# Attention probabilities of one head in four turned by DMA as two f16 parts, in a four-layer graph kernel

### What is the reference?

```python
# layer 0
scores = jnp.einsum('bihd,bjhd->bhij', Q, K) / jnp.sqrt(jnp.float32(hd))
soul_bias = a[:, :, None] + c[:, None, :] + b_g
scores = scores + (soul_bias + jnp.log(adjacency + EPS))[:, None, :, :]
attn = jax.nn.softmax(scores, axis=-1)
out = jnp.einsum('bhij,bjhd->bihd', attn, V).reshape(B, N, D)
return out + x
# layer 1: one head, rank-one logits with a mask
masked = q + jnp.swapaxes(k, 2, 1) + (1.0 - adj_mat) * NEG_INF
masked = jnp.where(masked >= 0, masked, LEAKY_SLOPE * masked)
out = jnp.einsum('bnm,bmh->bnh', jax.nn.softmax(masked, axis=-1), feat_proj)
return out + feats
# layer 2: layernorm, attention, feed-forward
weights = jax.nn.softmax(logits + (2.0 * adj - 1.0), axis=-1)
weights = weights * (0.25 + 0.75 * adj)
weights = weights / jnp.maximum(weights.sum(axis=-1, keepdims=True), 1e-06)
hidden = hidden + attended @ Wo + bo
ff = jax.nn.gelu(h2 @ Wf1 + bf1, approximate=False) @ Wf2 + bf2
return hidden + ff
# layer 3: attention, output product, layernorm
logits = logits + jnp.log(jnp.clip(adj, ADJ_MIN, None))[:, None, :, :]
out = out @ Wo.T + bo
return _layer_norm(x + out, gamma, beta)
```

### What does the change do?

In attentions 0 and 2 the units of one head in each group of four (units with u % 4 = 0, 16 of 64), and in attention 1 those in every second group (8 of 64), are no longer turned by PE. Pool splits their probabilities into a high and a low f16 part, SP turns each part with one DMA transpose into `pt_parts`, and PE weights them in three f16 products (high-high, high-low, low-high of V and P) in place of one f32 product; Pool splits V as well. DVE adds a constant to the exponent of these units in a small extra instruction, so that their probabilities are 2^15 times as large, with their sums. Buffers, the order of Pool's bias and weight work, of the log steps, and of the transfers that stack Q and K are rearranged. `by_dma`, `split_unit`, `sp_turn_unit` and `weigh_parts` are new.

```diff
+LIFT = 15 * 0.6931471805599453
...
+def by_dma(a, u):
+    return u % 4 == 0 and (a != 1 or u // 8 % 2 == 0)
+DMA_UNITS = [(a, u) for a in range(3) for u in range(UNITS) if by_dma(a, u)]
+DMA_NTH = {key: i + 1 for i, key in enumerate(DMA_UNITS)}
+def dma_home(u):
+    return u // 4 % 2, u // 8 % 2
+def dma_count(a, u):
+    return 16 * sum(dma_home(v) == dma_home(u) for _, v in DMA_UNITS[:DMA_NTH[a, u]])
...
+    low_units = sb("low_units", [P, 8])
+    v_parts = sb("v_parts", [P, 2, NT, 2, HD], F16)
+    late_bytes = staged[:, 1:3, :].rearrange("p i n -> p (i n)")
+    split_p = [home.bitcast(F16).rearrange("p (s n) -> p s n", s=2)
+               for home in (down_bytes[:, N:2 * N], late_bytes, late_bytes)]
+    pt_parts = flat.bitcast(F16).rearrange("p (b u s m q) -> p b u s m q", b=2, u=8, s=2, m=NT)
...
+    def probs_slot(a, u):
+        if u % 8 == 4:
+            return down_bytes[:, 0:N] if a == 0 else spare[:, :]
+        return probs[:, u % PROBS, :]
+    def low_slot(u):
+        at = u % PROBS if u % 8 != 4 else PROBS
+        return low_units[:, at:at + 1]
+    def lift_slot(u):
+        at = PROBS + 1 + u // 4 % 2
+        return low_units[:, at:at + 1]
+    def before_in_slot(u):
+        return u - (8 if u % 4 == 0 else 4)
+    def first_turned(a, u):
+        return u % 8 == (1 if by_dma(a, u // 8 * 8) else 0)
+    def sp_turn_unit(sp, a, u):
+        group, (n, b) = u // 8, dma_home(u)
+        if group >= 2:
+            sp.wait_ge(pe_pv, pvs_before[a] + group - 1)
+        elif u % 8 == 0:
+            sp.wait_ge(pe_turn, turn.filled((a, "V", V_PIECES - 1)))
+            for g, dmas in enumerate(CAT_DMAS):
+                sp.wait_ge(cat_in[g], 16 * (a + 1) * dmas)
+        for part, split in enumerate((p_hi, p_split)):
+            sp.wait_ge(split, DMA_NTH[a, u])
+            sp.dma_start_transpose(pt_parts[:, b, u % 8, part], split_p[a][:, part]).then_inc(turned_in[part][n][b], 16)
...
+    CAT_DMAS = (9, 6, 6)
     SBQ_DONE, KW_DONE, WG_DONE = 5, 5 + DC, 5 + 3 * DC
-    class Stacker:
-
-
-        def __init__(self, sp, layer):
-            self.sp, self.layer = sp, layer
-
-        def move(self, w, g, halves):
-
-            sp = self.sp
-            sp.wait_ge(v_lo, max(dense.lo_done[self.layer, "qk", QK[self.layer].index((g, w, h))] for h in halves))
-            n = slice(halves[0] * HALF, (halves[-1] + 1) * HALF)
-            for r, part in enumerate(PART_ROWS[w]):
-                sp.dma_start((q_cat, k_cat)[w][32 * r:32 * r + 32, HG * g:HG * g + HG, n], parts[:, w, part, g, n]
-                             ).then_inc(cat_in[g if (w, halves) != (0, (1,)) else 1], 16)
-
-    def sp_stack_parts(sp, layer):
-
-        both, stack = (0, 1), Stacker(sp, layer)
-        stack.move(0, 0, (0,))
-        stack.move(1, 0, (0,))
-        stack.move(1, 0, (1,))
-        stack.move(0, 0, (1,))
-        for w in range(2):
-            stack.move(w, 1, both)
+    def sp_stack(sp, layer, w, g, halves):
+        sp.wait_ge(v_lo, max(dense.lo_done[layer, "qk", QK[layer].index((g, w, h))] for h in halves))
+        n = slice(halves[0] * HALF, (halves[-1] + 1) * HALF)
+        for r, part in enumerate(PART_ROWS[w]):
+            sp.dma_start((q_cat, k_cat)[w][32 * r:32 * r + 32, HG * g:HG * g + HG, n], parts[:, w, part, g, n]
+                         ).then_inc(cat_in[2 if (w, halves) == (0, (1,)) else g], 16)
+    def sp_stack_first(sp, layer):
+        for w, half in ((0, 0), (1, 0), (1, 1)):
+            sp_stack(sp, layer, w, 0, (half,))
+        sp_stack(sp, layer, 0, 1, (0,))
+        sp_stack(sp, layer, 1, 1, (0, 1))
+    def sp_stack_rest(sp, layer):
+        for g in range(2):
+            sp_stack(sp, layer, 0, g, (1,))
...
+            for u in range(0, UNITS, 4):
+                sp_turn_unit(sp, 0, u)
+                if u % 8 == 4 and u >= 12:
+                    sp_load_late(sp, LATE_SLOTS + (u - 12) // 8)
+                if u % 16 == 12:
+                    pair_done(0, u // 16)
+            for q, late in enumerate(((11,), (12, 13), (14,), ())):
+                sp.wait_ge(v_low, UNITS + 2 * (q + 1))
+                for i in range(2):
+                    sp_load_adj(sp, NT + 2 * q + 4 + i)
+                for i in late:
+                    sp_load_late(sp, i)
+            sp_stack_first(sp, 2)
+            sp_stack_rest(sp, 2)
+            for u in range(0, UNITS, 4):
+                if by_dma(1, u):
+                    sp_turn_unit(sp, 1, u)
+                if u % 16 == 12:
+                    pair_done(1, u // 16)
+            sp_stack_first(sp, 3)
+            sp_stack_rest(sp, 3)
+            for u in range(0, UNITS, 4):
+                sp_turn_unit(sp, 2, u)
+                if u % 16 == 12 and u < 32:
+                    pair_done(2, u // 16)
...
+            def split_unit(a, u):
+                nth, whole, (hi, lo) = DMA_NTH[a, u], probs_slot(a, u), (split_p[a][:, part] for part in range(2))
+                before = [v for b, v in DMA_UNITS[:nth - 1] if b == a][-1:]
+                pool.wait_ge(a_exp, exps_before[a] + u + 1)
+                for v in before:
+                    n, b = dma_home(v)
+                    pool.wait_ge(turned_in[0][n][b], dma_count(a, v))
+                    pool.wait_ge(p_split, nth - 1)
+                pool.tensor_scalar(hi, whole, 1.0, 0.0, ALU.mult, ALU.add).then_inc(p_hi, 1)
+                for v in before:
+                    n, b = dma_home(v)
+                    pool.wait_ge(turned_in[1][n][b], dma_count(a, v))
+                pool.wait_ge(p_hi, nth)
+                pool.tensor_tensor(lo, whole, hi, ALU.subtract).then_inc(p_split, 1)
+            def split_v(a):
+                heads = v_sb[:, :, :].rearrange("p m (g x) -> p m g x", g=2)[:, :, :, 0:HD]
+                pool.wait_ge(turn_free["dve"], turn.nth[turn.index[(a, "V", V_PIECES - 1)]])
+                pool.tensor_scalar(v_parts[:, 0], heads, 1.0, 0.0, ALU.mult, ALU.add).then_inc(p_v, 1)
+                pool.wait_ge(p_v, 2 * a + 1)
+                pool.tensor_tensor(v_parts[:, 1], heads, v_parts[:, 0], ALU.subtract).then_inc(p_v, 1)
...
+            for n in range(2 * GROUPS):
+                split_unit(0, 4 * n)
+                if n == 0:
+                    split_v(0)
+                if n in (1, 3):
+                    bias(2 + n // 2)
+                if n % 2 == 0 and n >= 2:
+                    split_late(range(n // 2 - 1, n // 2))
+                if n % 2 and n >= 5:
+                    group = (n - 5) // 2
+                    residual(group)
+                    bias(4 + group)
             residual(6)
             bias(NT + 2)
             residual(7)
             for i in range(NT + 3, 2 * NT):
                 bias(i)
+                split_late(range(i - NT + 4, i - NT + 5))
+            split_late(range(12, len(LATE)))
             reciprocal_std(0, 0, 4)
             reciprocal_std(1, 4, 8)
...
+            gate(0)
+            gated(0)
+            gate(1)
+            gated(1)
+            split_unit(1, 0)
+            split_v(1)
+            split_unit(1, 4)
+            gate(2)
+            gated(2)
+            gate(3)
+            gated(3)
             for pair in range(PAIRS):
                 pool.wait_ge(v_normed, 4 * (pair // 2 + 1))
                 add_row(pair, R_BO[1])
-            for i in range(2 * NT + 2, 3 * NT):
-                bias(i)
+            split_unit(1, 16)
+            split_unit(1, 20)
+            gate(4)
+            gated(4)
+            gate(5)
+            gated(5)
+            split_unit(1, 32)
+            gate(6)
+            split_unit(1, 36)
+            gated(6)
+            gate(7)
+            gated(7)
+            split_unit(1, 48)
+            split_unit(1, 52)
...
+                split_unit(2, 4 * n)
+                if n == 0:
+                    split_v(2)
+                if n in (4, 5, 8, 9):
+                    clip(3 * NT + 4 + (4, 5, 8, 9).index(n))
...
+            def weigh_parts(group, m, term):
+                v_part, p_part = TERMS[term]
+                return pe.matmul(bank_o[0:HD, :], v_parts[:, v_part, m, group % 2, :],
+                                 pt_parts[:, group % 2, :, p_part, m, :].rearrange("p (n j) q -> p n j q", n=2)[:, :, 0, :],
+                                 start=(m == 0 and term == 0), stop=(m == NT - 1 and term == 2), skip_group_check=True)
...
+                    if 0 <= u < UNITS and not by_dma(a, u):
                         pe.wait_ge(a_exp, exps_before[a] + u + 1)
-                        turn_probs((a, "P", u), probs[:, u % PROBS, :], u)
+                        turn_probs((a, "P", u), probs_slot(a, u), u)
...
+                            if by_dma(a, 8 * group):
+                                for v in (8 * group, 8 * group + 4):
+                                    n, b = dma_home(v)
+                                    for part in range(2):
+                                        pe.wait_ge(turned_in[part][n][b], dma_count(a, v))
```

(84 more changed lines are left out.)

64 lines of the change are left out of this document (23 added, 41 removed).

### What does the profiler show before the change?

One profiled execution on the slowest core, in us unless ns is written; L12 is line 12 of the kernel. 1 busy time (PEld: TensorE's weight loads), 2 busy tenths in 40 slices (PEclk: granted clock), 3 DMA queues, 4 the chain that ended last, 5 costly groups with the idle time before them and its releaser, 6 DMA issues.

```text
span 584.0 us, 11746 instructions; the slowest of 8 cores (580.7 to 584.0 us)
## 1 busy us (share of the span) xinstructions
PE 548.4 (94%) x4538; PEld 372.9 (64%) x4538; DVE 481.7 (82%) x900; ACT 448.5 (77%) x773; POOL 183.2 (31%) x136
## 2 busy tenths in 40 slices
PE   5979999999998898989999999899998999999994
PEld 3556666666677783656676666546946667667662
DVE  4798999999759986899989999574159998998987
ACT  4489999998735545699989998596158998998970
POOL 1022827263534405964444230220150030300001
PEclk8998999999999898999999999999999999999999
DMA  8994404021102322912010200100068020200002
GB/s 236 199 182 187 132 13 125 21 97 33 74 1 74 142 74 54 147 17 74 1 73 2 71 4 1 73 2 1 1 107 110 1 74 1 73 1 2 2 2 72
DMA packets 16758, 37.33 MB, mean 64 GB/s; under 512 B 1984, under 2 KB 6592, under 8 KB 16448
## 3 DMA queue, kind: packets, MB, share of 16 engines
q1 hardware_dynamic: 16704, 36.59, 24.9%
HBM read 26.10 MB, written 1.05 MB: 46 GB/s over the span
## 4 chain that ended last, share of the span: by engine, by line
PE 63%; DVE 12%; ACT 8%; issue 7%; DMA 6%; SPq 2%; POOL 1%; POOLq 0%; DVEq 0%; ACTq 0%
PE bank_tr L778 25%; PE bank_o L809 15%; PE bank_sc L769 10%; PE bank_sc L435 10%; DMA k_cat<-pt 5%; ACT probs L1049 3%; DVE probs L1171 2%; DVE pt L1225 2%; PE bank_tr L845 2%; DVE probs L1395 2%; SPq L389 2%; DMA pt<-in_x_cols 1%; ACT pt L483 1%; ACT pt L1016 1%; ACT pt L484 1%
## 5 line engine op out<-in xcount | busy, mean ns | idle before, releaser
L1171 DVE CUSTOM_DVE_ANT_0 probs<-bank_sc,ring_adj 128x1024 f32<-128x1024 f32 x192 | 232.9, 1215 | 4.1 <-PE bank_sc L769 4.0
L1049 ACT ACTIVATE probs<-probs,low_units 128x1024 f32<-128x1024 f32 x192 | 220.3, 1147 | 12.0 <-DVE low_units L1171 9.3
L778 PE MATMUL bank_tr<-ident,probs 128*128 128x128 f32 x1600 | 219.2, 277 | 7.3 <-ACT probs L1112 3.3
L778 PEld LDWEIGHTS bank_tr<-ident,probs 128*128 128x128 f32 x1600 | 180.7, 141 | 66.7 <-issue 33.3
L1225 DVE COPY pt<-bank_tr 128x512 f32<-128x512 f32 x192 | 131.9, 687 | 27.8 <-PE bank_tr L778 25.2
L1016 ACT ACTIVATE pt<-bank_tr 128x512 f32<-128x512 f32 x208 | 122.0, 591 | 24.7 <-PE bank_tr L778 23.7
L769 PE MATMUL bank_sc<-k_cat,q_cat 96*128 96x512 f16 x384 | 115.1, 382 | 8.5 <-DMA k_cat<-pt 7.3
L809 PE MATMUL bank_o<-pt,v_sb 128*32 128x256 f32 x1536 | 101.5, 385 | 1.7 <-ACT pt L1016 1.7
L809 PEld LDWEIGHTS bank_o<-pt,v_sb 128*32 128x32 f32 x1536 | 40.9, 109 | 54.2 <-issue 34.8
L769 PEld LDWEIGHTS bank_sc<-k_cat,q_cat 96*128 96x128 f16 x384 | 37.4, 99 | 13.2 <-DMA k_cat<-pt 8.5
L688 POOL TENSOR_TENSOR small<-small,vec 128x4 f32<-128x4 f32 (+1 forms) x7 | 6.9, 981 | 121.9 <-DVE small L1285 121.9
(11 more groups left out here) (112 smaller groups left out, 567.2 us busy)
## 6 DMA issues: line engine op xcount, KB each, us to landing
ring_adj<-in_adj SPq DMA_DIRECT2D x32, 512.0 KB, 4.4
staged<-in_w_late SPq DMA_DIRECT2D x15, 256.0 KB, 2.7
q_cat<-pt SPq DMA_DIRECT2D x18, 128.0 KB, 3.8
k_cat<-pt SPq DMA_DIRECT2D x18, 128.0 KB, 3.8
q_cat<-pt SPq DMA_DIRECT2D x9, 256.0 KB, 8.9
k_cat<-pt SPq DMA_DIRECT2D x9, 256.0 KB, 11.7
rows<-in_rows SPq DMA_DIRECT2D x1, 1152.0 KB, 17.1
x_sb<-in_x_rows SPq DMA_DIRECT2D x1, 1024.0 KB, 12.0
```

The source lines that it names most:

```text
L778: last = pe.transpose(bank_tr[:, turn.bank((*key, i)), q * P:(q + 1) * P], src[:, (4 * i + q) * P:(4 * i + q + 1) * P], ident[:, :])
L1049: act.activation(probs[:, s % PROBS, :], probs[:, s % PROBS, :], ACT.Exp, scale=-1.0, bias=low_units[:, s % PROBS:s % PROBS + 1], accum_ou ...
L1171: dve.tensor_tensor_reduce(probs[:, u % PROBS, :], bank_sc[:, 2 * (u % 2):2 * (u % 2) + 2, :], ring_adj[:, tile % 4, :], -1.0, BIG, ALU.ad ...
```

### How long did it take before?

| | before |
|---|---|
| median of 3 runs | 585.93 us (585.49 to 585.95) |
| profiled execution | 586.06 us, span of the slowest core 584.0 us |
| PE busy | 548.4 us (94% of the span) |
| DVE busy | 481.7 us (82%) |
| ACT busy | 448.5 us (77%) |
| Pool busy | 183.2 us (31%) |
| cores | 580.7 to 584.0 us, mean granted clock 0.983 to 0.993 |
| chain of waits by engine | PE 63%, DVE 12%, ACT 8%, issue 7%, DMA 6% |
| chain by line | transposes of the probabilities (L778) 25%, weighted sums (L809) 15%, scores (L769) 10% |

### What did the forecast say?

PE was taken to bind the attentions, with DVE and ACT about even: 586 us, less 30 for 40 DMA-turned units at 0.75 us, plus about 4 for splits, Pool and tails, gives 560 us, range 547 to 594.

### What happened to the run time?

Run time went up by 1.3%.

The changed kernel takes 593.86 us (median; the kernel before 585.71 us beside it). The ratio is 1.0126, with a 95% interval of 1.009 to 1.0163: it is slower by 8 us. The forecast was 560 us. In some executions of these kernels the cores of one die show a lower granted clock and the time is longer; the times given are medians of the other executions.

What follows compares the result with a forecast made beforehand.

Steps and rivals of the forecast that it cites:

- PE binds, DVE and ACT right behind it, and each unit turned by DMA gives 0.75 us: Attentions: four units need 7.0 us on PE, about 6.9 on DVE and ACT; 0.75 us gained per DMA-turned unit.
- the step from 1.08 us of transposes to 0.75: Attentions: a DMA-turned unit takes 1.08 us of transposes off PE; 0.75 taken as real, since hand-overs cost more.
- the 30 us in the sum: All three attentions: 40 DMA-turned units (16, 8, 16) at 0.75 us each save 30 us.
- Pool's split and the transposes have seven steps, 14 us, before the weighted sum needs them, so they stay hidden: Attentions: Pool's split costs 3.6 us in some 7.3, transposes have about 14 us; both stay hidden.
- About 4 us go to the weight splits pushed into the mask layer, to Pool before the layernorms and to fuller tails: Mask layer, before the layernorms, and tails: these together cost about 4 us against the gain.
- The strongest way to the other side is a transpose that holds the queue 4.5 us or more: DMA queue: two parts at 4.5 us each make four units 9 us, kernel about 622 us; slower overall 0.20.
- The three f16 products cost nothing beside the f32 ones: Weighted sum on PE: three f16 products replace one f32 product beside three others of the group, given nothing.

### Why was the prediction wrong?

It forecast 560 us, 26 less than before; the kernel takes 593.9, 8 more. The main cause is the start of the attentions. The first DMA transposes come late there, and Pool, DVE and PE wait for them in a chain. In three stretches that end at unit 16 of an attention (a unit is 128 query rows of one head; from unit 4 in the first attention, from unit 8 in the others) the kernel takes 24.9 us more than before. With units 0 to 15 of each attention turned by PE again, and all else as in the change, it took 574.4 us, some 11 us faster than before.

- *PE binds, DVE and ACT right behind it, and each unit turned by DMA gives 0.75 us.* Right for the steady part of the last attention, where it was 0.75 us a unit (65.44 to 59.43 us over 8 of them). The size was luck: no measured number gave the step from 1.08 us of transposes to 0.75, and hand-overs were named as its reason. But PE was busy for 58.69 of these 59.43 us, so waits cost only 0.09 us a unit. The rest is that PE's busy times overlap: transposes, scores and weighted sums took 70.9 us there before, in a stretch of 65.4, and 61.1 after, in 59.4. Over all 30 such units from unit 16 on it was 0.59 us (17.8 us). In the second attention, where only half the groups have them, it was 0.37. So the 30 us in the sum were too large even without a stall: at 0.59 us 40 units give 24 us.
- *Pool's split and the transposes have seven steps, 14 us, before the weighted sum needs them, so they stay hidden.* This is the step that failed: the sum put them at nothing, and the three starts lost 24.9 us. Pool's split itself was as cheap as thought (3.2 us a unit). But the step took a transpose to be issued and served at once. In the first attention the first two pairs (a pair is the two parts of a unit) are issued behind 3.8 MB of loads on the same queue; the 16 DMA engines were full for 14 us (100.1%), and the first transposes took 9.1 us to land. The change had itself moved these loads there: before, they were issued 8 to 9 us earlier, and nothing waited for them. With 2.8 MB of them moved behind the transposes, the kernel took 585.7 us, 8 less, and the 12 units there 23.1 us instead of 37.4.
- *Nothing was said of what else waits for a transpose.* There is one split buffer, so unit 4 can't be split before unit 0 is turned; DVE's slot for unit 12 waits for that split (8.0 us), and PE for the turned unit. PE stood still for 9.9 us, and in the last 6.3 of them its granted clock was 0.50, the 1.2 GHz level. The Trainium skill, "TensorE: Matmul & The Clock Gate", Part 1, says that this clock falls when PE is idle and comes back with work; the trace agrees: from 41 to 44 us the granted clock was 1.00, and in the stretch from 41 to 72 us, which holds the stall, the mean granted clock was 0.67.
- *Nothing was said of the stacking transfers* (the copies that stack the parts of Q and K). In the second and third attention SP waited for all of them before it issued the first transposes, 7 us after they could have gone. Pool, waiting for unit 0 of the second attention, came late to a gate tile (made from the adjacency matrix; ACT takes its logarithm), and ACT waited 4.4 us for that. With the gate made first the kernel took 589.6 us, and the median core's loss there fell from 6.8 to 2.4 us; with the loads moved and the stacking wait taken from unit 0 as well, the kernel took 577.8.
- *About 4 us go to the weight splits pushed into the mask layer, to Pool before the layernorms and to fuller tails.* Right in size, and it was the splits alone: the stretch from the first attention's last unit to the second's first took 3.5 us more, the one with the second attention's tail and the feed-forward 0.04 more, and the last tail 0.4 less. With these splits and their loads alone moved in the kernel before, the part from the mask layer's first tile on took 3.1 us more, and the kernel 590.7 us, 5 more. The Trainium skill, "GPSIMD Engine Reference", section 1 (Specifications), says that Pool and VectorE share their interfaces to SBUF and contend when a DVE instruction has two SBUF inputs. The trace agrees: a Pool subtraction of 128 x 512 took 1.17 us in the attention and 2.24 us beside such DVE instructions in the mask layer.
- *The strongest way to the other side is a transpose that holds the queue 4.5 us or more.* The right place, the wrong reason, and its time (622 us) was far off. A transpose landed in 3.1 us (median of 48), and in the middle of the last attention PE waited for none. It was late for what stood ahead of it.
- *The three f16 products cost nothing beside the f32 ones.* Right as far as the trace tells: two key tiles of a group took 1.07 us of PE before and 1.06 after, and all weighted sums of the 32 units in the middle of the last attention 17.1 us before and after.

What stays open is whether the transposes were held by the order of the one queue or by the load on the 16 DMA engines themselves. Both were there; a load from another engine's queue was not tried. A smaller cause was only read from traces: with nothing before unit 16 turned by DMA, units 8 to 12 of the first attention still took 13.0 us for 7.8, where ACT waited 3.7 us for an adjacency tile that the change issues later. Over the eight cores this accounts for some 3 of the 14 us lost in the first attention; the tile was not put back alone.

### What carries over to other kernels?

A latency that the steady pipeline hides is not hidden at its start, where the queue is full of loads that were harmless as long as nothing waited for them. When a change puts a step of the inner loop on a DMA queue, list what is issued ahead of its first use, and follow each single buffer on the way: here one late transpose held a split buffer, a slot and a weighted sum. A load can be moved, but it then delays what stands behind it: 1.15 MB cost up to 5 us in the middle of the attention, nothing on some cores, and 3 to 7 us at its end on all of them. Look at every core: the slowest core's trace showed half of what one edit gave, and the seven others all of it.

### What did the runs show of the hardware?

A DMA transpose is cheap in latency and dear in DMA time. In a stretch of the last attention with nothing else on the queue (527 to 557 us), where nine transposes of 256 KB were issued:

```profile
DMA packets 8787, 2.23 MB, mean 75 GB/s; under 512 B 8784, under 2 KB 8784, under 8 KB 8784
...
q1 hardware_dynamic: 8784, 2.18, 46.9%
```

46.9% of 29.7 us are 13.9 us of all 16 engines, for 2.18 MB: 157 GB/s while busy, or 1.7 us of all 16 engines for one transpose, in packets of some 250 bytes. It lands 3.1 us after its issue (median). The transfers of the kernel before, which has no DMA transpose, moved 36.59 MB in 24.9% of 584.0 us, 252 GB/s while busy. The Trainium skill, "Advanced Engine Details and Errata", section X-Bar Transpose (TRN2), expects 350 to 400 GB/s of a transpose and as much speed as of a regular DMA; here it was 157 GB/s against 252, so the trace differs and decides.
